# Storing each half image in two transfers of 1 MB instead of one of 2 MB

**Profile.** How to read it: one execution, slowest core, us unless ns; L and a number is a source line. 1 busy time by engine, 2 the same in 40 slices (tenths; PEclk the granted TensorE clock), 3 DMA queues, 4 the chain that set the end, 5 groups by cost and what they waited for, 6 DMA issues and landing times.

```text
span 1296.0 us, 18885 instructions
## 1 busy us (share of the span) xinstructions
PE 1068.2 (82%) x4917; PEld 673.9 (52%) x4917; DVE 1190.2 (92%) x706; ACT 930.7 (72%) x1665; POOL 778.3 (60%) x1540
## 2 busy tenths in 40 slices
PE   1689898888889878888887887888888878878885
PEld 1456555555555545545554554555455555555552
DVE  3689999999999999998999999999999989999985
ACT  3777777777778777777777777677777767777771
POOL 0566667566666755665566556566665666565662
PEclk9998989998999998998899899899989989998997
DMA  9999999999999999999999999999999999999977
GB/s 343 408 363 409 420 429 432 430 431 431 429 426 429 430 432 430 431 430 427 427 426 425 421 422 429 423 419 423 423 416 428 415 418 421 426 426 416 424 337 318
DMA packets 38640, 539.28 MB, mean 416 GB/s; under 512 B 4454, under 2 KB 5734, under 8 KB 5734
## 3 DMA queue, kind: packets, MB, share of 16 engines
q1 hardware_dynamic: 20190, 270.61, 50.3%
q10 hardware_dynamic: 18432, 268.44, 48.6%
HBM read 270.60 MB, written 268.44 MB: 416 GB/s over the span
## 4 chain that ended last, share of the span: by engine, by line
DMA 52%; DVE 21%; PE 12%; issue 7%; POOL 4%; ACT 2%; SPq 1%; DVEq 0%; ACTq 0%; POOLq 0%
DMA out_dram<-img 34%; DMA img<-x_dram 19%; DVE img L246 11%; DVE block_sum L228 9%; PE l_ps L332 5%; PE up_ps L347 3%; PE small_ps L306 1%; POOL rest L603 1%; POOL stack L610 1%; POOL h L572 1%; PE shift_ps L358 1%; SPq L198 1%; PE l_ps L323 1%; ACT high L472 1%; ACT junk L423 1%
## 5 line engine op out<-in xcount | busy, mean ns | idle before, releaser
L246 DVE SCALAR_TENSOR_TENSOR img<-img,bias_sb,up_ps 128x1024 f32<-128x1024 f32 x512 | 624.8, 1275 | 76.6 <-PE up_ps L347 76.3
L228 DVE TENSOR_REDUCE block_sum<-img 128x64 f32<-128x4096 f32 x128 | 564.8, 4412 | 19.4 <-DMA img<-x_dram 19.2
L423 ACT ACTIVATE junk<-img,shift 128x2048 bf16<-128x2048 f32 x256 | 512.1, 2000 | 19.3 <-ACT shift L413 4.1
L347 PE MATMUL up_ps<-up_sb,stack 120*128 120x512 bf16 x1024 | 313.0, 399 | 94.4 <-POOL stack L610 49.1
L584 POOL TENSOR_TENSOR h<-h 128x256 f32<-128x256 f32 (+2 forms) x384 | 193.1, 503 | 311.7 <-ACT h L461 291.6
L323 PE MATMUL l_ps<-h,w_sb 128*128 128x288 f32 x1024 | 279.0, 416 | 6.9 <-ACT h L452 3.3
L323 PEld LDWEIGHTS l_ps<-h,w_sb 128*128 128x128 f32 x1024 | 190.4, 192 | 85.1 <-ACT h L461 27.1
L572 POOL TENSOR_TENSOR h<-neigh,centre 128x192 f32<-128x192 f32 x384 | 207.1, 575 | 10.0 <-ACT neigh L444 9.7
L358 PE MATMUL shift_ps<-up_sb 120*128 120x510 bf16 x693 | 196.7, 389 | 0.0
L347 PEld LDWEIGHTS up_ps<-up_sb,stack 120*128 120x128 bf16 x1024 | 77.3, 104 | 203.9 <-DVE img L246 101.8
L332 PE MATMUL l_ps<-w_sb,nb_sum 128*120 128x256 f32 x512 | 163.6, 477 | 4.1 <-POOL nb_sum L594 4.1
(11 more groups left out here) (27 smaller groups left out, 628.4 us busy)
## 6 DMA issues: line engine op xcount, KB each, us to landing
img<-x_dram SPq DMA_DIRECT2D x128, 2048.0 KB, 16.0
out_dram<-img ACTq DMA_DIRECT2D x128, 2048.0 KB, 28.0
up_sb<-up_w_dram SPq DMA_DIRECT2D x1, 960.0 KB, 12.4
w_sb<-w_dram SPq DMA_DIRECT2D x1, 512.0 KB, 13.2
w_sb<-w_dram SPq DMA_DIRECT2D x2, 256.0 KB, 13.4
group_sb<-group_w_dram SPq DMA_DIRECT2D x1, 128.0 KB, 2.2
bias_sb<-biases_dram SPq DMA_DIRECT2D x1, 3.0 KB, 12.9
part_sb<-part_w_dram SPq DMA_DIRECT2D x1, 0.9 KB, 9.0
```

Source lines behind the costliest of these rows:

```text
L228: nc.vector.tensor_reduce(block_sum[:, slot(c), t, :].rearrange("p (a b) -> p a b", a=GRID), img[:, slot(c), t, :].rearrange("p (a r b s) ...
L246: nc.vector.scalar_tensor_tensor(out=pix, in0=pix, scalar=b3_sb[:, t:t + 1], in1=up_ps[:, q % 2, :], op0=ALU.add, op1=ALU.add).then_inc(ad ...
L347: mm = nc.tensor.matmul(up_ps[:, q % 2, b * 512:(b + 1) * 512], stack[:, slot(c), half * C + t * P:half * C + (t + 1) * P], up_sb[:, pix:p ...
L423: nc.scalar.activation(junk[:], img[:, slot(c), t, part * SQ:(part + 1) * SQ], ACT.Square, bias=shift64[:, slot(c), t:t + 1], scale=-64.0, ...
```

**Timings so far.**

- time, median of 3 runs: 1296.86 us (1293.71 to 1298.07)
- profiled execution, its own time: 1297.86 us
- span of the profile: 1296.0 us
- VectorE (DVE) busy: 1190.2 us, 92%
- TensorE (PE) busy: 1068.2 us, 82%
- ScalarE (ACT) busy: 930.7 us, 72%
- GpSimd (POOL) busy: 778.3 us, 60%
- HBM read and written: 270.60 MB and 268.44 MB, 416 GB/s over the span

**Task.**

```
x: (64, 256, 64, 64) float32
v  = group_norm(x, 32 groups)
fs = v.reshape(B, C, 8, 8, 8, 8).mean(axis=(3, 5))          # 8 x 8 grid
nb = nine neighbours of every cell of the padded fs
pairs = concat(centre, nb)                                  # 512 features
h   = relu(pairs @ w1 + b1)
h   = relu(h @ w2 + b2)
agg = (h @ w3 + b3).mean(over the nine neighbours)
out = x + resize(agg, (64, 64), bilinear)
```

**Change tried.** A store now covers two chunks of a block, 128 rows of 8 KB (every row of a block is 16 KB), and is issued by ScalarE in four parts per image, each after two more additions. The four issues have these places in ScalarE's step c: parts 2 and 3 (block 1 of image c - 2) at the step's start and after the reading of the first layer; parts 0 and 1 (block 0 of image c - 1) after the first ReLU and after the first half of the squares of block 1. A block's two parts count on one semaphore, and SyncE waits for twice the count, so a reload waits for both.

```diff
             def reload(c, t):
-                sp.wait_ge(store_done[slot(c)][t], landed(shifted(c, -RING)))
+                sp.wait_ge(store_done[slot(c)][t], 2 * landed(shifted(c, -RING)))
                 load(c, t)
...
             for k in range(B - RING, B):
                 for t in range(CT):
-                    sp.wait_ge(store_done[k % RING][t], landed((None, k)))
+                    sp.wait_ge(store_done[k % RING][t], 2 * landed((None, k)))
...
-            def store(c, t):
-
-                act.wait_ge(added, num(c) * CH + NCH * (t + 1))
-                act.dma_start(out_v[num(c) * CT + t], img[:, slot(c), t, :]).then_inc(store_done[slot(c)][t], 16)
+            def store(c, part):
+
+                t, pix = part // 2, slice(part % 2 * SQ, (part % 2 + 1) * SQ)
+                act.wait_ge(added, num(c) * CH + NCH // 2 * (part + 1))
+                act.dma_start(out_v[num(c) * CT + t][:, pix], img[:, slot(c), t, pix]) \
+                    .then_inc(store_done[slot(c)][t], 16)
...
             def step(c):
+                if exists(c, -2):
+                    store(shifted(c, -2), 2)
                 if exists(c, -1):
                     middle_part(shifted(c, -1), 0)
                     middle_part(shifted(c, -1), 1)
                 if exists(c):
                     read_first_layer(c)
                 if exists(c, -2):
-                    store(shifted(c, -2), 1)
+                    store(shifted(c, -2), 3)
                 if exists(c, 1):
                     squares(shifted(c, 1), 0, 1)
                 if exists(c):
                     relu1(c, 0)
                     relu1(c, 1)
+                if exists(c, -1):
+                    store(shifted(c, -1), 0)
                 if exists(c, 1):
                     read_shift(shifted(c, 1), 1)
                     squares(shifted(c, 1), 1, 0)
                 if exists(c, -1):
-                    store(shifted(c, -1), 0)
+                    store(shifted(c, -1), 1)
```

**Estimate beforehand.** The prediction took the transfers to bound the kernel in its steady part, with all 16 DMA engines full. It summed 1296.9 - 2.4 (end) + 1 (packets) = 1295.5 us, range 1287 to 1307.

**Effect.** Run time stayed within half a per cent, up by 0.41%.

The changed kernel takes 1301.36 us (median of 17 runs, 1298.22 to 1308.52) against 1296.86 us before; the ratio is 1.0041, 95% interval [1.0028, 1.0054], so it is about 5.3 us slower. The profiled execution took 1308.52 us, span 1306.7 us, and is the longest of the 17, so its trace shows the loss larger than it usually is.

What follows compares the result with a forecast made beforehand.

Steps and rivals of the forecast that it cites:

- the packet term: Saturated middle: twice as many store packets, of 8 KB, could cost 9 us; about 1 us of it was counted.
- The gain: End of the span: half the last store moves during the last two additions, leaving about 3.9 of 6.3 us: -2.4 us.
- the early half gains nothing in the full middle: Middle: first half queued some 2.4 us earlier, but the reload waits for the second; middle stays within a few us.
- ScalarE's added issues and waits fall into idle time: ScalarE: added issues, some 0.3 us each, fall into its idle time, over a quarter of the span.
- The strongest way to the other side: Saturated middle: packet time counts in full, 1296.9 + 9 - 2.4 = 1303.5 us; chance of slower 0.29.

**Why the prediction was wrong.**

The prediction gave 1295.5 us, 2.4 us won at the end and 1 us lost to packets, and the kernel took 1301.36 us, ratio 1.0041 [1.0028, 1.0054]: inside its range, but on the other side of no change.

**The main cause of the measured outcome:** in the middle of the span the DMA engines have no idle time (share 1.01 before and after), so every ns of a packet counts, and the same bytes in shorter rows and more transfers take longer. With only the stores split into two transfers of 8 KB rows, issued as late as before, the kernel was slower by a ratio of 1.0101, 13.1 us. That loss has two parts of about equal size. Short rows alone, in one transfer, cost 6.3 us, 4.3 to 8.2 by its interval (ratio 1.0029 in a kernel that leaves out 0.39% of the stores' bytes, an estimated 2.5 us). Two transfers instead of one, with rows still 16 KB, cost 7.0 us, 4.4 to 9.6 (ratio 1.0054). Together they are 13.3 us, against 13.1 measured for both at once. Issuing the first half early gives 7.8 us of this back, and that leaves the 5.3 us.

**The step that failed** was the size of the packet term. The prediction priced it from the rates in the middle of the profile before: it took the gap between 425 and 432 GB/s as time per packet, 9 us for twice as many store packets. It then counted 1 us of it, for no reason that a row gave, although it had said itself that the transfers bound the middle and that all 16 engines were full. In a saturated stretch a cost per packet has nowhere to hide. A packet of 16 KB takes 611 ns and one of 8 KB 309 ns, so 7 ns more per 16 KB; over 16384 rows and 16 engines that is 7.2 us, close to the 6.3 us measured. That the priced 9 is near as well is luck: the 425 and 432 GB/s are slices of one kernel with the same packets of 16 KB in all of them, so their gap says nothing of the time per packet. Of the 18432 packets that it took for rows of 16 KB, 2048 were semaphore writes of 4 bytes. The Trainium skill, DMA: Bandwidth & Descriptors, "Why small descriptors are slow (HBM only)", tells of a fixed overhead per packet and works it out for a descriptor of 256 bytes. The trace agrees in kind, and has it still at 8 KB: 7 ns on 611, or 1.1% of the time.

**A term was missing:** the number of transfers. The 128 additional transfers cost 7.0 us, 55 ns each, of which the additional semaphore writes (2048 of 9 ns over 16 engines) are 1.2 us. The difference between two transfers and one with short rows, 13.1 - 6.3 = 6.8 us, agrees with that. By what mechanism was not settled. The runs that show the term share a second trait: each of their transfers writes every other 8 or 16 KB of an output block and not one stretch of 2 MB, and no run tells that from the number of transfers. Splitting the loads in two as well cost 5 us more in all (ratio 1.0080 [1.0055, 1.0105] against 1.0041 [1.0028, 1.0054]), where the stores' two parts together cost 13, so it is not shown to be a toll on every transfer.

**The gain was right in kind and too small.** The prediction had 2.4 us from the last store. The trace shows 2.2 us there: 6.9 us from the last addition to the end before, 4.7 us after. With the change made for the last image alone the ratio was 0.9981 [0.9961, 1.0002], 2.5 us faster but not clear of noise. The early issue as a whole is worth more, 1.0101 - 1.0041 = 0.6% or 7.8 us, the difference between both halves issued late and the first half issued early. It lies at the ends. In the last 64 us the DMA share is 0.75 with both halves late and 0.81 with the first half early, and the rate 314 and 335 GB/s; in the first 130 us the rate is 374 and 388 GB/s. At the 423 GB/s of the middle these are an estimated 3 and 4 us. The part at the start is the less certain one: the kernel before and the one changed for the last image alone do the same there, and their profiles have 381 and 392 GB/s.

**The sum** by these runs is 6.3 + 7.0 - 7.8 = 5.5 us against 5.3 measured; the prediction had 1 - 2.4. The 7.8 is itself taken from the measured time of the changed kernel, so what the sum tests is only 6.3 + 7.0 against 13.1.

**What held:** that the early half gains nothing in the full middle. From 324 to 648 us and from 972 to 1200 us the rate was 423 and 418 GB/s with both halves late, 425 and 411 with the first half early, and 429 and 422 before. That ScalarE's added issues and waits fall into idle time is not contradicted: in the middle the DMA share stays 1.01, and the kernel with early issues is faster than the one with late ones. The strongest way to the other side, packet time in full, was given as 1303.5 us; that branch came true in its direction and in what it says of packets. That its figure is only 2 us off is partly luck: it lacks 7.0 us for the additional transfers and some 5 us of the gain, and these nearly cancel.

**What to carry to other kernels.**

Where a profile shows the DMA engines full, a split of a transfer is a cost and not a neutral regrouping: ask for the time per packet (here 309 ns for 8 KB against 611 for 16 KB) and count it over all bytes, and expect something for the additional transfers too. What an earlier issue wins is won only where the queue has gaps, at the ends, so try the split only there (here 0.9981 [0.9961, 1.0002], not yet clear of noise). A cost that is priced from the saturated engine's own packets belongs into the sum in full.

**What the runs showed of the hardware.**

- With each store as two transfers of 64 neighbouring channels the kernel is far slower than with two of 64 alternate channels and the same rows: ratio 1.0621 against 1.0054 to the kernel before, and 6.8 us against 4.1 us for the fastest 1 MB. The Trainium skill, SBUF — State Buffer, "Door 1: The DMA port swizzle", says that bandwidth depends on how many of the 16 ports the partitions reach, and by its formula partitions 0 to 63 reach half of them. The trace agrees in direction: store packets of 681 ns in the mean over neighbouring channels against 613.8 over alternate ones.
- Stores in two transfers with rows of 4 KB gave a ratio of 1.0397, some 51 us, where the median packet of 159 ns accounts for 16384 x (4 x 159 - 611) / 16 = 26 us. By the mean packet of 167.7 ns against 613.1 it would be 59 us, so the longer packets are enough to explain the rest; why they were longer stays open.
- With short store rows beside long load rows, loads land sooner and stores later: in one transfer of two short rows a load took 12.2 us and a store 32.8 us, against 16.0 and 28.0 before, as if the two queues took turns by numbers of packets and not by bytes.
